# A third head of every four transposed by VectorE and DMA, two places for q and k, and four-tile loads in one transfer

## The diff under test

- Head 2 joins heads 0 and 1: in the slots 0 to 27 it is transposed in blocks by VectorE and moved by DMA. A block transfer has 96 KB in place of 64 KB, and their number stays. TensorE and ScalarE keep head 3 alone there. In the last 4 slots all is as before.
- q and k have two places in place of three, and WORK_AT is reordered for that.
- The loads of adj, of x of the second batch and of the residual are one transfer each in place of four.
- v's weights are staged in blocks_t, one VectorE step of them moves from slot 0 to slot 1, and SyncE waits for their split before the second pair's transfers.
- The attention's high and low parts, the output weights and the layer norm of the second batch are placed in other slots.

```diff
-QK_SLOTS = 3
-WORK_AT = {0: ("q", 1), 1: ("k", 1), 2: ("v", 2), 3: ("v", 3), 4: ("q", 2), 5: ("k", 2), 6: ("q", 3),
-           7: ("k", 3), 9: ("q", 4), 10: ("k", 4), 11: ("v", 4), 13: ("v", 5), 14: ("v", 6), 15: ("v", 7),
-           16: ("q", 5), 17: ("k", 5), 19: ("q", 6), 20: ("k", 6), 21: ("q", 7), 23: ("k", 7), 24: ("o", 0),
+QK_SLOTS = 2
+WORK_AT = {0: ("q", 1), 1: ("k", 1), 2: ("v", 2), 3: ("v", 3), 4: ("q", 2), 5: ("k", 2), 7: ("q", 3),
+           8: ("k", 3), 9: ("v", 4), 10: ("v", 5), 11: ("q", 4), 12: ("k", 4), 13: ("v", 6), 15: ("q", 5),
+           16: ("k", 5), 17: ("v", 7), 19: ("q", 6), 20: ("k", 6), 21: ("o", 0), 23: ("q", 7), 24: ("k", 7),
            25: ("o", 1), 27: ("o", 2), 28: ("o", 3), 29: ("p", 0), 30: ("p", 1), 31: ("p", 2)}
-BLOCK_HEADS = (0, 1)
+BLOCK_HEADS = (0, 1, 2)
+def act_copies(n):
+
+    return (3,) if n < BLOCK_SLOTS else (2, 3)
...
-OUTPUT_WEIGHTS_AT = {18: 0, 19: 1, 20: 2, 21: 3}
+OUTPUT_WEIGHTS_AT = {18: (0, 1), 19: (2,), 20: (3,)}
+ATTENTION_AT = {9: 0, 12: 1, 16: 2, 20: 3, 24: 4, 28: 5}
...
-APPLY_AT = {4: (0, 1), 5: (2, 3)}
+APPLY_AT = {4: (0,), 5: (1,), 6: (2,), 7: (3,)}
...
-        probs_t = sb("probs_t", [P, 2, 2, T, 2 * P], F32)
-        blocks_t = sb("blocks_t", [P, 2, T, 2, T, 2, DH], F32)
+        probs_t = sb("probs_t", [P, 2, T, 2 * P], F32)
+        blocks_t = sb("blocks_t", [P, 2, T, 2, T, len(BLOCK_HEADS), DH], F32)
-        blocks = sb("blocks", [P, 2, T, 2, T, 2, DH], F32)
+        blocks = sb("blocks", [P, 2, T, 2, T, len(BLOCK_HEADS), DH], F32)
...
             def load_adj(b):
-                for t in range(T):
-                    sp.dma_start(adj_sb(b)[:, t, :], adj[b, t * P:(t + 1) * P, :]).then_inc(adj_in, DMA)
+                sp.dma_start(adj_sb(b), adj[b].rearrange("(t p) n -> p t n", p=P)).then_inc(adj_in, DMA)
...
+                if n == 3:
+
+                    sp.wait_ge(w_split["v"], SPLITS["v"])
                 if n % 2 == 1:
                     pair = n // 2
                     sp.wait_ge(blocks_ready, len(BLOCK_HEADS) * (n + 1))
...
             for n in range(SLOTS):
                 scores(n)
+                if n > BLOCK_SLOTS:
+                    transpose_probs(n - 1, 2)
                 if n > 0:
-                    transpose_probs(n - 1, 2)
                     transpose_probs(n - 1, 3)
```

More of the change, by code:

```diff
@@ L54, with act_copied_by @@
     SIDE_AT.setdefault(4 * _u + 6, []).append(("d", _u))
+def act_copies(n):
+    return (3,) if n < BLOCK_SLOTS else (2, 3)
+def act_copied_by(n, j):
+    return sum(len(act_copies(m)) for m in range(n)) + act_copies(n).index(j) + 1
 def ring_order():
@@ L60, in ring_order @@
         if n > 0:
-            order += [("T", n - 1, j) for j in (2, 3)]
+            order += [("T", n - 1, j) for j in act_copies(n - 1)]
         order += SIDE_AT.get(n, [])
@@ L68 @@
 RING = ring_order()
-ACT_COPIES = (2, 3)
 VECTOR_COPIES = (0, 1)
-OUTPUT_WEIGHTS_AT = {18: 0, 19: 1, 20: 2, 21: 3}
+OUTPUT_WEIGHTS_AT = {18: (0, 1), 19: (2,), 20: (3,)}
+ATTENTION_AT = {9: 0, 12: 1, 16: 2, 20: 3, 24: 4, 28: 5}
 RESIDUAL_AT = {9: 0, 10: 1, 12: 2, 13: 3}
@@ L186, in emptied @@
                 _, n, j = item
-                if j in ACT_COPIES:
-                    return act_copied, n * len(ACT_COPIES) + ACT_COPIES.index(j) + 1
+                if j in act_copies(n):
+                    return act_copied, act_copied_by(n, j)
                 return vector_copied, (n - BLOCK_SLOTS) * len(VECTOR_COPIES) + VECTOR_COPIES.index(j) + 1
@@ L224, in last_blocks_t @@
             return blocks_t[:, pair % 2, :, :, :, :, :].rearrange("p a s y h i -> p (a s y h i)").rearrange(
-                "p (j c n) -> p j c n", j=2, c=T)[:, j, :, :]
+                "p (j c n) -> p j c n", j=len(BLOCK_HEADS), c=T)[:, j, :, :]
         def staged(name):
@@ L230, in staged @@
             if name == "v":
-                return probs_t[:, 1, :, :, :].rearrange("p a t n -> p (a t n)").rearrange("p (c n) -> p c n", c=C)
+                return blocks_t[:, 1, :, :, :, :, :].rearrange("p a s y h i -> p (a s y h i)")[:, 0:C * D].rearrange(
+                    "p (c n) -> p c n", c=C)
             return x_sb[:, :, :]
@@ L241, in load_adj @@
             def load_adj(b):
-                for t in range(T):
-                    sp.dma_start(adj_sb(b)[:, t, :], adj[b, t * P:(t + 1) * P, :]).then_inc(adj_in, DMA)
+                sp.dma_start(adj_sb(b), adj[b].rearrange("(t p) n -> p t n", p=P)).then_inc(adj_in, DMA)
             def load_residual(b):
-                for t in range(T):
-                    sp.dma_start(residual(b)[:, t, :], x[b, t * P:(t + 1) * P, :]).then_inc(
-                        last_res_in if b == B - 1 else res_in, DMA)
+                sp.dma_start(residual(b)[:, :, :], x[b].rearrange("(t p) n -> p t n", p=P)).then_inc(
+                    last_res_in if b == B - 1 else res_in, DMA)
             def store(b, t):
@@ L266, in _ @@
             sp.wait_ge(h_full, T)
-            for t in range(T):
-                sp.dma_start(x_sb[:, t, :], x[1, t * P:(t + 1) * P, :]).then_inc(x_in, DMA)
+            sp.dma_start(x_sb[:, :, :], x[1].rearrange("(t p) n -> p t n", p=P)).then_inc(x_in, DMA)
             for n in range(BLOCK_SLOTS):
@@ L317, in residual_bias @@
                 pool.wait_ge(bo_in, DMA)
-                pool.wait_ge(landed, T * DMA)
+                pool.wait_ge(landed, DMA)
                 pool.tensor_tensor(residual(b)[:, t, :], residual(b)[:, t, :], bo_all[:, :],
@@ L386, in _ @@
                     residual_bias(0, RESIDUAL_AT[n], res_in, res_ready)
-                if n in OUTPUT_WEIGHTS_AT:
-                    c = OUTPUT_WEIGHTS_AT[n]
+                for c in OUTPUT_WEIGHTS_AT.get(n, ()):
                     pool.wait_ge(w_in["o"], DMA)
@@ L395, in _ @@
                                        ALU.subtract).then_inc(w_split["o"], 1)
-                if n >= 8 and n % T == 0:
-                    attention_lo((n - 8) // T)
+                if n in ATTENTION_AT:
+                    attention_lo(ATTENTION_AT[n])
                 if n in LAST_RESIDUAL_AT:
@@ L465, in copy_transposed @@
                 item = ("T", n, j)
-                if n == 2 and j == ACT_COPIES[0]:
-                    act.wait_ge(w_split["v"], 2)
                 act.wait_ge(ring_full, ring_number(item) + 1)
                 wait(act, value_done, n // 2 - 1)
-                act.copy(probs_t[:, (n // 2) % 2, j - 2, :, (n % 2) * P:(n % 2 + 1) * P],
+                to = probs_t[:, (n // 2) % 2, :, :] if j == HG - 1 else last_blocks_t(n // 2, j)
+                act.copy(to[:, :, (n % 2) * P:(n % 2 + 1) * P],
                          ring_bank_of(item)[:, :].rearrange("p (c n) -> p c n", c=T)).then_inc(act_copied, 1)
@@ L496, in _ @@
                         side(item)
-                if n > 0:
+                if n > BLOCK_SLOTS:
                     copy_transposed(n - 1, 2)
@@ L506, in _ @@
                 exponential(n, 2)
-                if n >= 8 and n % 4 == 0:
-                    attention_hi((n - 8) // 4)
+                if n in ATTENTION_AT:
+                    attention_hi(ATTENTION_AT[n])
                 exponential(n, 3)
@@ L525, in row_stats @@
                 if b > 0:
-                    dve.wait_ge(x_in, T * DMA)
+                    dve.wait_ge(x_in, DMA)
                 for t in tiles:
@@ L553, in convert_mask @@
             def convert_mask(b, t):
-                dve.wait_ge(adj_in, (b + 1) * (T * DMA))
+                dve.wait_ge(adj_in, (b + 1) * DMA)
                 dve.tensor_scalar(mask_q[:, t, :], adj_sb(b)[:, t, :], 0, MASKED, ALU.is_equal,
@@ L656, in _ @@
                 if n == 0:
+                    convert_mask(0, 2)
+                if n == 1:
                     weights_lo("v")
-                    convert_mask(0, 2)
                     convert_mask(0, 3)
@@ L808, in transposed @@
                 if j not in BLOCK_HEADS:
-                    return probs_t[:, pair % 2, j - 2, c, :]
+                    return probs_t[:, pair % 2, c, :]
                 if 2 * pair >= BLOCK_SLOTS:
@@ L817, in values @@
                 u = n // T
-                pe.wait_ge(act_copied, (n + 2) * len(ACT_COPIES))
+                pe.wait_ge(act_copied, act_copied_by(n + 1, 3))
                 if n >= BLOCK_SLOTS:
```

## What the kernel has to compute

```python
h = jnp.maximum(_layernorm(x, axis=-1), 0.0)
q, k, v = heads(h @ Wq + bq), heads(h @ Wk + bk), heads(h @ Wv + bv)
scores = jnp.einsum('bhqd,bhkd->bhqk', q, k) * scale
scores = jnp.where(mask[:, None] == 0, -jnp.inf, scores)
attn = jax.nn.softmax(scores, axis=-1)
out = jnp.einsum('bhqk,bhkd->bhqd', attn, v)
x = x + out.transpose(0, 2, 1, 3).reshape(b, s, D_MODEL) @ Wo + bo
```

## Baseline

| what | value |
| --- | --- |
| time, median of 3 runs | 231.89 us (231.85 to 232.87) |
| the profiled execution's own time | 233.15 us |
| span of its slowest core (core 2) | 231.4 us |
| spans of the 8 cores | 225.3 to 231.4 us |
| TensorE busy | 203.9 us (88%) |
| ScalarE busy | 161.2 us (70%) |
| VectorE busy | 155.9 us (67%) |
| GpSimd busy | 89.7 us (39%) |
| transfers of blocks | 224, 64 KB each, 2.0 us median from issue to landing |
| mean DMA rate | 120 GB/s |

### Its profile

The page is one execution under the profiler, slowest core; times in us unless marked ns, Lnnn a source line. Parts: engine busy times, 40 slices in busy tenths (PEclk is TensorE's granted clock), DMA queues, the critical chain, the costliest instruction groups (busy, mean ns, idle before and its releaser), DMA issues.

```text
span 231.4 us, 5064 instructions; the slowest of 8 cores (225.3 to 231.4 us)
## 1 busy us (share of the span) xinstructions
PE 203.9 (88%) x1705; PEld 145.6 (63%) x1705; DVE 155.9 (67%) x391; ACT 161.2 (70%) x380; POOL 89.7 (39%) x88
## 2 busy tenths in 40 slices
PE   6578679989999999959999969998999896899994
PEld 6456457656776667736767747665757673576673
DVE  3666799548686887587858667766948790665524
ACT  2272957747776899696969796978978894476720
POOL 2164433012233555327003561994444062462520
PEclk9999999999999999999999999999999997999999
DMA  6999302434024745643434934433344754360004
GB/s 153 268 307 281 128 1 69 104 80 104 12 72 106 214 106 152 189 107 94 106 94 104 246 99 103 103 91 96 85 105 106 214 119 104 92 215 6 0 3 181
DMA packets 17682, 27.88 MB, mean 120 GB/s; under 512 B 4204, under 2 KB 4216, under 8 KB 17656
## 3 DMA queue, kind: packets, MB, share of 16 engines
q1 hardware_dynamic: 17656, 27.55, 44.9%
HBM read 10.75 MB, written 2.10 MB: 56 GB/s over the span
## 4 chain that ended last, share of the span: by engine, by line
SPq 37%; PE 27%; issue 9%; ACT 7%; DMA 3%; DVE 2%; POOL 2%; POOLq 0%; ACTq 0%; DVEq 0%
SPq L283 35%; PE work L704 9%; PE ring L803 4%; ACT probs L461 4%; PE score L792 4%; PE value L832 3%; DMA x_sb<-in_x_dram 3%; PE ring L704 3%; ACT probs_t L471 3%; PE score L840 1%; PE ring L728 1%; PE score L843 1%; PE score L841 1%; SPq L243 1%; SPq L247 1%
## 5 line engine op out<-in xcount | busy, mean ns | idle before, releaser
L572 DVE CUSTOM_DVE_ANT_0 probs<-score,mask_q 128x512 f32<-128x512 f32 x128 | 80.6, 685 | 36.2 <-PE score L792 31.8
L461 ACT ACTIVATE probs<-probs,top 128x512 f32<-128x512 f32 x128 | 91.8, 722 | 3.2 <-DVE top L572 3.1
L471 ACT COPY probs_t<-ring 128x512 f32<-128x512 f32 x64 | 37.0, 579 | 37.0 <-PE ring L803 37.0
L803 PE MATMUL ring<-identf,probs 128*128 128x128 f32 x288 | 40.1, 280 | 0.9 <-ACT probs L461 0.6
L803 PEld LDWEIGHTS ring<-identf,probs 128*128 128x128 f32 x288 | 30.9, 141 | 15.1 <-issue 8.7
L832 PE MATMUL value<-blocks_t,v_sb 128*32 128x256 f32 x256 | 32.4, 397 | 8.1 <-DMA blocks_t<-blocks 7.0
L590 DVE STREAM_TRANSPOSE blocks<-probs 128x512 f32<-128x512 f32 x56 | 36.5, 687 | 3.5 <-DMA blocks_t<-blocks 2.1
L792 PE MATMUL score<-qk 32*128 32x512 f32 x384 | 31.2, 425 | 3.4 <-DVE top L572 3.4
L832 PE MATMUL value<-probs_t,v_sb 128*32 128x256 f32 x256 | 32.4, 397 | 0.0
L832 PEld LDWEIGHTS value<-blocks_t,v_sb 128*32 128x32 f32 x256 | 15.1, 113 | 20.1 <-issue 11.6
L792 PEld LDWEIGHTS score<-qk 32*128 32x128 f32 x384 | 16.0, 183 | 16.2 <-issue 10.7
(11 more groups left out here) (119 smaller groups left out, 323.1 us busy)
## 6 DMA issues: line engine op xcount, KB each, us to landing
blocks_t<-blocks SPq DMA_DIRECT2D x224, 64.0 KB, 2.0
x_sb<-in_x_dram SPq DMA_DIRECT2D x12, 256.0 KB, 5.8
probs<-in_L_gnn_Wq_dram SPq DMA_DIRECT2D x2, 512.0 KB, 9.1
probs<-in_L_gnn_Wk_dram SPq DMA_DIRECT2D x1, 1024.0 KB, 12.2
res<-in_adj_dram SPq DMA_DIRECT2D x4, 256.0 KB, 9.5
probs_t<-in_L_gnn_Wv_dram SPq DMA_DIRECT2D x1, 1024.0 KB, 15.1
res<-in_x_dram SPq DMA_DIRECT2D x4, 256.0 KB, 4.0
x_sb<-in_adj_dram SPq DMA_DIRECT2D x4, 256.0 KB, 4.2
```

The costliest lines, as they stand in the source:

```text
L461: act.activation(probs[:, n % 2, j, :], probs[:, n % 2, j, :], ACT.Exp, bias=top[:, n, j:j + 1], scale=-1.0, accum_out=sums[:, n, j:j + 1] ...
L471: act.copy(probs_t[:, (n // 2) % 2, j - 2, :, (n % 2) * P:(n % 2 + 1) * P], ring_bank_of(item)[:, :].rearrange("p (c n) -> p c n", c=T)).t ...
L572: dve.tensor_tensor_reduce(probs[:, n % 2, j, :], score_bank[j][:, :], mask_q[:, n % T, :], -SCALE, POS_MAX, ALU.add, ALU.min, top[:, n, j ...
L803: mm = pe.transpose(to[:, c * P:(c + 1) * P], probs[:, n % 2, j, c * P:(c + 1) * P], identf[:, :])
```

## Expected

The prediction took SyncE's block issues and TensorE, about 90% busy, to share the pace of 6.0 us a slot. TensorE's 15 us less about 5 us given back made 10 us off 231.9: 222 us, range 214 to 231.

## On the chip

Run time went up by 1.4%.

The changed kernel takes 235.53 us (235.17 to 235.94), against 232.09 us for the kernel before in the same comparison. The ratio is 1.014, with a 95% interval of 1.009 to 1.018. It is slower by 1.4%, where the prediction had it faster. Times here are medians of all runs of a kernel, while ratios and their intervals come from the fast runs alone.

What follows compares the result with a forecast made beforehand.

Steps and rivals of the forecast that it cites:

- The floor: SyncE's issuing of sixteen block transfers for a pair of slots, claimed to take 10.2 to 11 us, their number unchanged.
- the pair's average of 12 us: Pace of a pair of slots from first to last block transfer, read as 28 slots of 6.0 us each.
- allows 5.1 to 5.5 us a slot: The slot time that SyncE's issues of 10.2 to 11 us for a pair would permit, against 6.0 us before.
- whether 96 KB lengthen an issue: SyncE's block transfers: issue time taken as unchanged; 0.1 us more each was named as a way to 238 us.
- value products that wait for later blocks: TensorE's value products waiting for block transfers, one of three terms claimed to give back about 5 us together.
- two other terms: SyncE's issue time and the tighter VectorE and ScalarE loop, sharing the about 5 us given back.
- The way to the other side: Issues longer by 0.1 us, or SyncE a wait behind in each pair: 12.5 us a pair, 238 us; slower 0.15.
- TensorE's 15 us: Half of TensorE's eight transposes of a slot removed in 28 slots, 0.55 us each, claimed to free 15 us.
- 67% over the span: VectorE's busy share, from which 19 us of added block transposes were claimed to fit mostly in idle time.
- The loop of maximum, exponentials and transposes: Loop through VectorE and ScalarE, with a third exponential added, claimed at 4.7 us and waits, just under the new pace.
- The loads in one transfer: Larger loads in SyncE's queue, claimed to remove nine issues of about half a microsecond, 4 us.

## Afterwards

### Why the prediction was wrong

In short: while SyncE has sixteen block transfers to issue for each pair of slots, work taken from TensorE gives nothing back in the later slots (four transfers in place of sixteen took 12.5 us off the changed kernel). And beside these sixteen issues the blocks of the third head, half as many bytes again, land late and cost 4.9 us (230.6 us with 64 KB moved in each transfer, 235.5 with 96), which turns a small gain into a loss of 1.4%.

**The floor was seen, and then set against the wrong pace.** The prediction read that SyncE puts out sixteen block transfers for a pair in 10.2 to 11 us, and that the change keeps their number. It still took 10 us off the time. The trace before had the answer. This is the head of its chain of waits from 100 to 180 us, by line; line 283 issues the block transfers:

```profile
by line: SPq L283 91.5%; issue 7.0%; SPq L247 1.3%; SPq L276 0.8%; SPq L171 0.1%
```

SyncE waited 0.2 us for VectorE from 100 to 203 us, so there was next to nothing to gain there by work taken off the other engines. The prediction set the floor against the pair's average of 12 us over the whole stretch, but that average holds the early pairs, where SyncE waited for work. The 80 transfers from 123.52 us on are five pairs in 55.51 us, 11.1 us each, already 5.55 a slot. The step that failed is "allows 5.1 to 5.5 us a slot", taken as room from an average of 6.0 that the later slots did not have. Measured: the changed kernel put out its fifth pair 3.2 us earlier (at 87.5 us in place of 90.7), and from there on it lost this lead, so that its last block transfer was out at 203.4 us in place of 203.2. With four transfers for a pair in place of sixteen the kernel before took 224.8 us in place of 232.1, and the changed kernel 223.0 in place of 235.5.

**The main cause of the slower time is the bytes beside these issues, a term that the sum had too small.** The prediction asked whether 96 KB lengthen an issue. They do not: the median issue is 591 ns before and 592 after. For value products that wait for later blocks it had a part of 5 us given back, shared with two other terms, and it did not ask how long a transfer of 96 KB takes to land. But the blocks land late where a load of 1 MB shares the DMA engines: the medians from issue to landing behind the loads of adj, of the output weights and of the last residual went from 2.0, 3.4 and 2.0 us to 5.6, 5.3 and 4.8. With 64 KB moved in each transfer from the third pair on and all else as in the changed kernel, the medians were 4.1, 3.4 and 2.6, and it took 230.6 us (ratio to before 0.989, 0.985 to 0.993) against 235.5. So the bytes cost 4.9 us: without them the change would have been a gain of about 1%, and with them it is a loss of 1.4%. They cost that only beside the sixteen issues: with four transfers for a pair all of these bytes were moved, nothing waited for them, and the time was 223.0 us. The landing holds up two engines at once, TensorE for the value product and VectorE for the place in blocks, and then SyncE, which has nothing to issue until VectorE has transposed. That the 4.9 us come through these waits is read from the traces, where the waits of the value products fall from 10.9 to 6.1 us with the bytes; no run moved the loads away from the blocks.

The page "DMA: Bandwidth & Descriptors" of the Trainium skill, section "Rules for kernel authors", says that transfers from different engines run on the same 16 DMA engines and interleave, and that spreading them saves issue time alone. In this trace SyncE issues the blocks and the loads alike, and that the two share the DMA engines agrees with it (share 0.85, landings later); issuing them from another engine was not run here.

**The way to the other side was named with the wrong mechanism.** It had SyncE "a wait behind in each pair", or a longer issue, and 238 us. SyncE did fall behind, but not in each pair: by 4.3 us at one pair and 6.9 in all, by waiting for VectorE and not by longer issues.

**TensorE's 15 us were sized too high.** Four matmuls of a slot's eight transposes are gone, as forecast, but they free 1.09 - 0.66 = 0.43 us and not 0.55, so 28 slots give 12 us; TensorE's busy time on these transposes fell from 40.1 to 28.3 us. And with four transfers for a pair in both kernels the changed one is just 1.8 us shorter, 223.0 against 224.8. From 100 to 180 us the kernel before then has TensorE busy for 98% and VectorE for 77%, and the changed one has TensorE at 94% and VectorE at 89% (67% over the span was read as room). The loop of maximum, exponentials and transposes, which the prediction put at "4.7 us and waits", is close to the pace itself. Another part is lost where the granted clock is lower: with four transfers the change gave some 5 us on cores with a mean clock of 0.99, but the slowest core, with 0.959, had 221.2 us, where cores with 0.99 had 216 to 217.

**The loads in one transfer were right, and small.** The prediction had 4 us of SyncE's queue for them. Such a load took 0.58 us of the queue in place of 2.0, which is 4.3 us for the three of them between the block transfers. With four transfers for each load again the changed kernel took 236.5 us, 1.0 us more, inside the interval.

### What to carry to other kernels

When a queue's issues stand end to end in the chain of waits, count the issues that a change leaves, for that stretch and not over the span: here taking work off TensorE gave nothing back in the stretch where SyncE's issues made 91.5% of the chain. Then look at the bytes by themselves, since a transfer whose issue costs the same can land later (here a median of 5.3 us in place of 3.4 behind a 1 MB load), and each landing that frees a buffer is a wait for the engine that fills it. Fewer issues for the same bytes, with the waits for landings gone as well, were worth 7.3 us in the kernel before and 12.5 in the changed one.

### What the runs showed of the hardware

- The issue of a block transfer took about the same time at each of its sizes: a median of 591 ns for 64 KB, 592 for 96 KB, 587 for 256 KB and 588 for 384 KB. Single ones took from 0.46 to 1.9 us. The four 1 MB loads among the blocks took 0.58 to 0.59 us each in the changed kernel, and 0.37 to 1.2 us with four block transfers for a pair.
- TensorE's granted clock was down in the work right after one of its waits. In slot 21 of the changed kernel TensorE was nearly idle from 153.2 to 156 us. The windows view of four stretches (granted clock: third number from the end):

```profile
150.00:153.20 3.20, 3.20 (x47) 1.54 (x45) 2.02 (x6) 2.78 (x8) 2.45 (x4) 1.00 0.65 154
153.20:156.00 2.80, 0.76 (x9) 0.52 (x5) 2.52 (x9) 1.79 (x4) 2.72 (x4) 1.00 0.65 157
156.00:159.40 3.40, 3.40 (x9) 2.63 (x10) 1.82 (x5) 1.63 (x6) 1.69 (x2) 0.51 0.67 160
159.40:164.00 4.60, 4.60 (x57) 2.88 (x55) 2.42 (x7) 2.27 (x5) 1.29 (x1) 0.99 0.64 154
```

The clock stood at half (1.2 of 2.4 GHz) for the first eight matmuls behind the wait, 0.63 us each in place of 0.39, and the twelve of the product took 4.58 us where twelve such matmuls take 2.75 elsewhere. The same is seen behind the wait for the late landing, where the value product took 3.6 us in place of 1.9. So these waits cost TensorE more than their length, and with 112 matmuls fewer and more waits its busy time fell by 3.5 us only. The page "TensorE: Matmul & The Clock Gate" of the Trainium skill, in Part 1, ties the clock to how busy TensorE has been. These rows agree: TensorE was busy for 0.76 of 2.80 us before the clock fell, and for all of the 3.40 us before it rose.
